# A four-stage graph network on one core: counting four tiles per product, the edge join moved to TensorE, score tables in pairs, and products of 3, 25, 48 and 65 rows filled to 128

## What was changed

Five things are changed together.

1. The histogram takes four tiles in one product (128 columns of `hot_hi` against 128 columns of `hot_lo`), without an inner loop. The four diagonal blocks of the result are added at the end with four identity products (`hist_folded`). The flag `unsorted` is read ahead of that.
2. The message stage loses `join` on VectorE. TensorE turns the edge rows and the gathered rows round one after the other into the same accumulation, eight identity products for a group where there were four.
3. `score_tables` runs in pairs with two buffers of `xs` and `Tt`; the copies out of PSUM are shared by VectorE (heads 0 and 2) and ScalarE (heads 1 and 3).
4. Operands of 3, 25, 48 and 65 rows (the bias rows, the running counts, the one-hot lines, `xsT` with `Wqk`, `uT` with `Wvo`) get 128 rows, the added ones set to zero once. The instructions that fill them write the same rows as before.
5. The semaphores of the square roots in the norms are shared between stages.

```diff
@@ sort_edges
-        CONSTS = 8
+        CONSTS = 10
...
+                c.inc(pool.memset(ident[:], 1.0))
...
-                        dve.wait_ge(hot_used, (i + k - 1) * HG)
+                        dve.wait_ge(hot_used, i + k - 1)
                         count_onehots(i + k, k)
-                dve.wait_ge(hot_used, TILES)
-                dve.tensor_copy(hist_sb[:], hist[:]).then_inc(hist_done, 1)
-
                 dve.wait_ge(falls_done, 1)
-                dve.tensor_scalar(unsorted[:], falls_ps[0:1, :], 1.0, None, ALU.min).then_inc(flag_ready, 1)
+                dve.tensor_scalar(unsorted[:], falls_ps[0:1, 0:1], 1.0, None, ALU.min).then_inc(flag_ready, 1)
+                dve.wait_ge(hot_used, TILES // HG)
+                dve.tensor_copy(hist_four[:], hist[:]).then_inc(hist_copied, 1)
+                dve.wait_ge(hist_folded, 1)
+                dve.tensor_copy(hist_sb[:], falls_ps[0:his, 1:]).then_inc(hist_done, 1)
...
                 def count_group(i, k, first=False):
                     pe.wait_ge(hot_ready, i * 4 + 4)
-                    for t in range(HU):
-                        ins = count_tile(k, t, first and t == 0)
-                    ins.then_inc(hot_used, HU)
-                    with pe.Fori(HU, HG - HU + 1, HU) as t:
-                        for j in range(HU):
-                            ins = count_tile(k, t + j)
-                        ins.then_inc(hot_used, HU)
+                    for t in range(0, HG, FOUR):
+                        ins = pe.matmul(hist[:], hot_hi[k][:, t:t + FOUR, :].rearrange("p t h -> p (t h)"), hot_lo[k][:, t:t + FOUR, :].rearrange("p t l -> p (t l)"),
+                                        start=first and t == 0, stop=False, skip_group_check=True)
+                    ins.then_inc(hot_used, 1)
...
+                for t in range(FOUR):
+                    ins = pe.matmul(falls_ps[0:his, 1:], ident[:, t * his:(t + 1) * his], hist_four[:, t * los:(t + 1) * los], start=(t == 0), stop=(t == FOUR - 1))
+                ins.then_inc(hist_folded, 1)
@@ load_shared
-    sb("Wvo", [D + 1, HEADS, D])
-    sb("Wqk", [D + 1, HEADS, D + 1])
+    sb("Wvo", [P, HEADS, D])
+    sb("Wqk", [P, HEADS, D + 1])
...
-    sb("We_bias", [BIAS_ROWS, J * D], BF16, stack=by_dst)
-    sb("Wm_bias", [BIAS_ROWS, J * D], BF16, stack=by_dst)
-    sb("ones_bias", [BIAS_ROWS, P], BF16, stack=by_dst)
+    sb("We_bias", [P, J * D], BF16, stack=by_dst)
+    sb("Wm_bias", [P, J * D], BF16, stack=by_dst)
+    sb("ones_bias", [P, P], BF16, stack=by_dst)
@@ edges_and_ranks
-        hot_line = [sb(f"hot_line{k}", [HL, J, P], F16) for k in range(4)]
+        hot_line = [sb(f"hot_line{k}", [P, J, P], F16) for k in range(4)]
...
-        base = pair("base", [HI, J + 1, LO])
-        parts = pair("parts", [HI, J + 1, 2, LO], F16)
+        base = pair("base", [P, J + 1, LO])
+        parts = pair("parts", [P, J + 1, 2, LO], F16)
...
-                    pe.matmul(base_ps, s["ident"][0:HI, 0:HI], before.unsqueeze(1).broadcast_to([HI, J + 1, LO]), start=True, stop=False, skip_group_check=True)
+                    pe.matmul(base_ps, s["ident"][:, 0:HI], before.unsqueeze(1).broadcast_to([P, J + 1, LO]), start=True, stop=False, skip_group_check=True)
...
-                        ins = pe.matmul(found_ps[:, t], hot_line[r % 4][0:HI, t, :], parts[r % 2][:, t], start=True, stop=True)
+                        ins = pe.matmul(found_ps[:, t], hot_line[r % 4][:, t, :], parts[r % 2][:, t], start=True, stop=True)
...
+                for padded in hot_line + base + parts:
+                    dve.memset(padded[:], 0.0).then_inc(started, 1)
@@ gather_sum (the message stage)
                 def flip(v, r, turn):
-                    pe.wait_ge(joined, v + 1)
-                    frm = got[r % GB]
+                    b = r % GB
+                    pe.wait_ge(attr_loaded[b], arrival(r, turn, 16))
                     wait(pe, turned_ready, v - 1)
+                    to = flipped[r % 2]
                     for t in range(J // 2):
-                        ins = pe.transpose(flipped[r % 2][:, t, :], frm[:, 2 * t:2 * t + 2, :].rearrange("p t f -> p (t f)"), s["ident"][:])
+                        pe.matmul(to[:, t, :], attr[b][:, 2 * t:2 * t + 2, :].rearrange("p t f -> p (t f)"), s["ident"][:], start=(t == 0), stop=False, skip_group_check=True)
+                    pe.wait_ge(arrived[b], arrival(r, turn, 16 * J))
+                    for t in range(J // 2):
+                        ins = pe.matmul(to[:, t, :], got[b][:, 2 * t:2 * t + 2, :].rearrange("p t f -> p (t f)"), s["ident"][:],
+                                        start=False, stop=(t == J // 2 - 1), skip_group_check=True)
                     ins.then_inc(flip_ready, 1)
...
-                def join(v, r, turn):
-                    b = r % GB
-                    dve.wait_ge(attr_loaded[b], arrival(r, turn, 16))
-                    dve.wait_ge(arrived[b], arrival(r, turn, 16 * J))
-                    dve.tensor_tensor(got[b][:], got[b][:], attr[b][:], ALU.add).then_inc(joined, 1)
...
-                        wait(sp, joined, u - GB + 1)
+                        wait(sp, flip_ready, u - GB + 1)
@@ score_tables
-        xs = sb("xs", [P, NG, D + 1])
+        xs = [sb(f"xs{k}", [P, NG, D + 1]) for k in range(2)]
-        xsT = sb("xsT", [D + 1, NG, P])
+        xsT = sb("xsT", [P, NG, P])
-        Tt = sb("Tt", [D + 1, NG * per_tile, HEADS, BY_SRC.width])
+        Tt = [sb(f"Tt{k}", [D + 1, NG * per_tile, HEADS, BY_SRC.width]) for k in range(2)]
...
+        BY_DVE, BY_ACT = (0, 2), (1, 3)
+            def copy_heads(eng, copy, heads, mine, i, k, n):
+                wait(eng, stored[k], n * 16)
+                for m, h in enumerate(heads):
+                    eng.wait_ge(t_ready, i * HEADS + h + 1)
+                    for b, (t0, t1) in enumerate(SPLIT):
+                        copy(Tt[k][:, t0 * per_tile:t1 * per_tile, h, :],
+                             t_ps[h % 2][:, b, 0:(t1 - t0) * P].rearrange("k (b n) -> k b n", n=BY_SRC.width)).then_inc(mine, 1)
...
+                def run(i, k, n):
+                    if not (known(i) and i == LAST):
+                        prepare(i + 1, 1 - k)
+                    copy_heads(dve, dve.tensor_copy, BY_DVE, dve_copied, i, k, n)
...
                     for h in range(HEADS):
-                        if h >= 2:
-                            pe.wait_ge(t_copied, (i * HEADS + h - 1) * 2)
+                        by, copied = ((0, dve_copied), (1, act_copied))[h % 2]
+                        wait(pe, copied, i * 4 + h // 2 * 2)
@@ attention_out
-        uT = [sb(f"uT{k}", [D + 1, HEADS, B, BY_SRC.width]) for k in range(2)]
+        uT = [sb(f"uT{k}", [P, HEADS, B, BY_SRC.width]) for k in range(2)]
...
+                for k in range(2):
+                    dve.memset(uT[k][:], 0.0).then_inc(cleared, 1)
...
-                        act.activation(uT[t % 2][:].rearrange("k h b n -> k b h n"), flipped[t % 2][:], ACT.Copy).then_inc(uT_ready, 1)
+                        act.activation(uT[t % 2][0:D + 1].rearrange("k h b n -> k b h n"), flipped[t % 2][:], ACT.Copy).then_inc(uT_ready, 1)
```

More of the change, by code:

```diff
@@ L132, in sort_edges @@
         HG = TILES // 16
-        HU = 8
+        FOUR = 4
         parts = {l.name: (sb(l.name + "_hi", [P, TILES], BF16), sb(l.name + "_lo", [P, TILES], BF16)) for l in LISTS}
@@ L148, in sort_edges @@
         ones_row = sb("ones_row", [1, P], F32)
-        hist = ps("hist", [his, los])
+        hist = ps("hist", [FOUR * his, FOUR * los])
+        falls_ps = ps("falls_ps", [P, 1 + los])
+        hist_four = sb("hist_four", [FOUR * his, FOUR * los], F32)
+        ident = sb("ident", [P, P], F32)
         hist_sb = sb("hist_sb", [his, los], F32)
@@ L172, in sort_edges @@
         hist_done = sem("hist_done")
+        hist_copied = sem("hist_copied")
+        hist_folded = sem("hist_folded")
         spilled = sem("spilled")
@@ L216, in _ @@
                 c.inc(pool.memset(ones_row[:], 1.0))
+                c.inc(pool.affine_select(out=ident[:], in_=ident[:], compare_op=ALU.is_equal, fill=0.0, base=0, pattern=[[-1, P]], channel_multiplier=1))
             @block.vector
@@ L392, in _ @@
             def _(pe):
-                def count_tile(k, t, first=False):
-                    return pe.matmul(hist[:], hot_hi[k][:, bass.ds(t, 1), :].squeeze(1), hot_lo[k][:, bass.ds(t, 1), :].squeeze(1), start=first, stop=False, skip_group_check=True)
                 def count_group(i, k, first=False):
                     pe.wait_ge(hot_ready, i * 4 + 4)
-                    for t in range(HU):
-                        ins = count_tile(k, t, first and t == 0)
-                    ins.then_inc(hot_used, HU)
-                    with pe.Fori(HU, HG - HU + 1, HU) as t:
-                        for j in range(HU):
-                            ins = count_tile(k, t + j)
-                        ins.then_inc(hot_used, HU)
+                    for t in range(0, HG, FOUR):
```

(85 more changed lines are left out.)

25 lines of the change are left out of this document (11 added, 14 removed).

## What the kernel has to compute

```python

# layer 0: sum of edge features into nodes, then a three-layer perceptron
agg = segment_sum(edge_attr, dst, N)
h = relu(concat([x, agg]) @ W0 + b0); h = relu(h @ W1 + b1); h = h @ W2 + b2
# layer 1: two mean aggregations (SAGE)
agg = segment_sum(h[src], dst) / maximum(cnt, 1)[:, None]
...
# layer 2: messages (GINE); only the second pair of weights reaches the output
ea  = silu(edge_attr @ We + be)
msg = silu(maximum(x[src] + ea, 0.0) @ Wm + bm)
agg = segment_sum(msg, dst, N)
...
# layer 3: attention over edges grouped by src, 4 heads
scores = einsum('ehd,ehd->eh', Q[src], K[tgt]) / 8 * node_vec[src][:, None]
attn = softmax of scores over the edges of one src
out  = segment_sum(V[tgt] * attn[:, :, None], src) @ Wo + bo
```

## Baseline

| what | value |
|---|---|
| median of 3 runs | 12989.49 us (12950.13 to 12993.52) |
| the profiled execution's own time | 13036.86 us |
| its span in the profile | 13035.0 us |
| TensorE matmul busy | 8044.5 us, 62% |
| VectorE busy | 6005.3 us, 46% |
| ScalarE busy | 1981.6 us, 15% |
| GpSimd busy | 8416.4 us, 65% |
| granted TensorE clock, mean | 0.595 |

### Profiler output for the unedited kernel

One profiled execution on the slowest core, in us unless ns is written; L12 is line 12 of the kernel. 1 busy time (PEld: TensorE's weight loads), 2 busy tenths in 40 slices (PEclk: granted clock), 3 DMA queues, 4 the chain that ended last, 5 costly groups with the idle time before them and its releaser, 6 DMA issues. The chain is left out here.

```text
span 13035.0 us, 182920 instructions
## 1 busy us (share of the span) xinstructions
PE 8044.5 (62%) x42379; PEld 7036.7 (54%) x42380; DVE 6005.3 (46%) x20709; ACT 1981.6 (15%) x5191; POOL 8416.4 (65%) x9107
## 2 busy tenths in 40 slices
PE   4399999984333334433333556666656677777768
PEld 3277777763333334333333555555552677777768
DVE  3377777774222223322222433333353555555544
ACT  0011111110000000000000011111100444444443
POOL 0077777745777775677777477777740777777761
PEclk9955555565555555555555555555555777777777
DMA  0222222211111111111111122212212222222252
GB/s 8 29 64 63 64 63 63 63 34 24 27 26 27 26 27 22 29 26 27 26 27 27 22 53 52 52 51 51 51 29 57 50 52 52 52 52 53 52 45 21
DMA packets 832526, 534.85 MB, mean 41 GB/s; under 512 B 512698, under 2 KB 654312, under 8 KB 830827
## 3 DMA queue, kind: packets, MB, share of 16 engines
q0 software_dynamic: 279040, 233.47, 10.0%
q1 hardware_dynamic: 552954, 295.63, 8.5%
HBM read 439.75 MB, written 88.35 MB: 41 GB/s over the span
## 5 line engine op out<-in xcount | busy, mean ns | idle before, releaser
L1931 POOL DMA_INDIRECT att_got<-rows,att_idx x2064 | 1963.9, 951 | 596.2 <-issue 553.1
L1261 POOL DMA_INDIRECT l_got<-rows,l_window x1664 | 1629.0, 979 | 503.7 <-issue 502.9
L937 POOL DMA_INDIRECT src_table<-l_row_window,l_at x1664 | 1595.4, 959 | 550.1 <-issue 477.0
L1261 POOL DMA_INDIRECT l1a_ring<-rows,l1a_window x1664 | 1571.7, 945 | 503.8 <-issue 496.8
L1261 POOL DMA_INDIRECT l1b_ring<-rows,l1b_window x1664 | 1571.6, 944 | 503.7 <-issue 497.5
L1307 PE MATMUL l1a_total<-l1a_ring,l1a_onehot 128*128 x3520 | 807.4, 421 | 1343.7 <-DMA l1a_ring<-rows,l1a_window 1340.1
L1307 PE MATMUL l1b_total<-l1b_ring,l1b_onehot 128*128 x3520 | 807.4, 421 | 1334.0 <-DMA l1b_ring<-rows,l1b_window 1330.2
L1307 PEld LDWEIGHTS l1a_total<-l1a_ring,l1a_onehot 128*128 128x128 f32 x3520 | 767.2, 330 | 1383.9 <-issue 1383.9
L1307 PEld LDWEIGHTS l1b_total<-l1b_ring,l1b_onehot 128*128 128x128 f32 x3520 | 767.2, 330 | 1374.1 <-issue 1374.1
L1962 PE MATMUL att_flipped<-ident,att_got 128*97 128x128 f32 x2064 | 442.6, 351 | 705.5 <-DMA att_got<-rows,att_idx 645.1
L1337 DVE TENSOR_TENSOR l1a_onehot<-dst_local,l1a_iota 128x1024 f32<-128x1024 f32 x220 | 268.5, 1221 | 1266.4 <-PE l1a_total L1307 1265.9
(11 more groups left out here) (385 smaller groups left out, 14556.9 us busy)
## 6 DMA issues: line engine op xcount, KB each, us to landing
att_Tt<-T SPq DMA_DIRECT2D x2064, 32.5 KB
ea<-l_made SPq DMA_DIRECT2D x208, 256.0 KB
l_attr<-ea SPq DMA_DIRECT2D x208, 256.0 KB
l_ring<-in_edge_attr_dram SPq DMA_DIRECT2D x207, 256.0 KB
att_got<-rows,att_idx POOLq DMA_INDIRECT x2064
src_table<-l_row_window,l_at POOLq DMA_INDIRECT x1664
l1a_ring<-rows,l1a_window POOLq DMA_INDIRECT x1664, 2.4
l1b_ring<-rows,l1b_window POOLq DMA_INDIRECT x1664, 2.4
```

The costliest lines, as they stand in the source:

```text
L937: pool.indirect_dma_start(src_table, bass.IndirectOffsetOnAxis(ap=at[r % 2][:, t:t + 1], axis=0), row_window[r // HALF][:, r % HALF * J + ...
L1261: pool.indirect_dma_start(to(r)[:, t, 0:D], None, rows, bass.IndirectOffsetOnAxis(ap=at, axis=0)).then_inc(arrived[r % GB], 16)
L1931: pool.indirect_dma_start(got[k][:, t, 0:D], None, rows, bass.IndirectOffsetOnAxis(ap=idx[k][:, t:t + 1], axis=0)).then_inc(gathered[k], 16)
```

## On the chip

The edit saved 2.4% of the run time.

The changed kernel took 12663.78 us in the median of 4 runs (12653.15 to 12672.23), against 12981.72 us (12950.13 to 12993.52) for the kernel before: ratio 0.9758, 95% interval 0.9739 to 0.9778, some 314 us faster. The result lies inside the predicted range, 54 us above the predicted time.

What follows compares the result with a forecast made beforehand. GpSimd's indirect DMAs were taken to bound the edge, gather, message and attention stages, TensorE the histogram. Terms: -182 - 95 - 57 - 35 - 15 + 5 = -379, so 12610 us; range 12530 to 12710.

Steps and rivals of the forecast that it cites:

- The -182: Histogram: a quarter of the products without the inner loop leaves VectorE's one-hots as the limit; -182 us.
- Score tables: Score tables: pairing removes most gaps, full rows lift the clock; about 150 us, -95; only 30 saved at 1.2 GHz.
- Message stage: Message stage: without VectorE's join an indirect DMA costs 945 ns on GpSimd instead of 979; -57 us.
- Edge stage: Edge stage: a higher TensorE clock returns half of GpSimd's 73 us idle beyond issue; -35 us.
- Last stage: Last stage: already near full clock at 0.87 with TensorE 96% busy; -15 us.
- Clearing: Clearing the padded buffers: adds about 5 us.
- The strongest way to a slower kernel: Message stage TensorE-bound at 1.2 GHz by eight flips: 416 us over 208 groups, about 13026 us; chance of slower 0.01.
- the two large terms: Histogram at -182 us and score tables at -95 us.

## Review

### Why the time came out as it did

**The main cause: the inner loop of the histogram is gone (about 184 of 314 us).** The prediction gave -182 us to the histogram, read from the time that VectorE waited for TensorE, and ascribed it to a quarter of the products and the missing loop together. The size was right (the trace shows -193 from first to last product, +6 up to the next stage); of the two reasons the number of products had no part. With one tile per product and 1,664 products as before, but with constant addresses and no loop, the kernel's ratio to the one before was 0.9858, 184 us less (158 to 210), and TensorE did 104 products in 2.95 us: the same as the 26 wide products (2.96 us). In the loop eight products took 1.56 us. Either form leaves TensorE waiting 84.4 us for VectorE's one-hots, which are then the limit, so the four-tile products and the fold bring nothing beyond the unrolling. The -182 did not hang on which of the two did it, since it was taken from VectorE's own pace.

The trace of the kernel before tells where a round's 1.56 us went. With constant addresses products start every 27 ns. In the loop they start 148 ns apart on average, with one register operation of 64 ns on TensorE's sequencer between every two, and from the last product of a round to the first of the next 526 ns pass, with a branch of mostly 215 ns in between. Of the 1.35 us by which a round is longer than eight products at 27 ns, 0.85 us lie between its products and 0.50 us at its end. The eight products ahead of each loop have constant addresses and start 27 ns apart, and the last of them sends the same signal as a round does; the next product starts 37 ns (median) after it, so the signal is not what held the others back. That is read from the records; no run removed the branch alone or the register operations alone. The Trainium skill, "TensorE: Matmul & The Clock Gate" (section "Wait — 56ns, not 53.3ns?"), states a floor of about 25 ns from start to start for short products; the 27 ns here agree with it, while the loop's 148 ns within a round are far above it.

**Score tables: predicted -95, measured -113 between the profiles and about -100 against the stage's usual length.** The prediction expected full rows to lift the clock and pairs to close gaps, and 150 us for the stage, which from 251 us would be -101 and not the -95 that it booked. Both halves of the mechanism were right; it erred on the pairs alone, to which it gave 30 us on the premise that the clock would stay at 1.2 GHz. The stage and its hand-over to attention took 290 us before, 224 with only the rows filled, 223 with only the pairs, 177 with both. The filled rows took the granted clock from 0.55 to 0.97, near the upper of its two levels (2.4 GHz), while TensorE was busy for just two thirds of the stage (118 of 178 us); with 65 rows it had been busy for four fifths and stayed mostly at 1.2 GHz. The pairs alone closed most of the gaps (TensorE busy for 157 of 182 us), with the clock at 0.70, and saved 45 to 67 us. The old form took 269 to 290 us in four executions, 279 on average, so the usual gain is nearer to 100 than to 113. The Trainium skill, "TensorE: Matmul & The Clock Gate" (section "What's actually happening"), ties the clock to how busy the engine has been. These runs show that the rows of the operands count as well: the same 420 products in the same form of the stage ran at 0.55 to 0.63 with 65 rows and at 0.97 with 128. Why zero rows do that no run here shows.

**Message stage: predicted -57, the kernel gained 25.** The prediction read 979 ns against 945 ns per indirect DMA and blamed VectorE's join. The cause was right, the size belongs to one execution. With the join alone removed the kernel was 25 us faster (12 to 38). An issue on GpSimd is stretched from 0.945 to about 1.42 us (median) when it begins while VectorE adds two 128x512 f32 tiles in SBUF, from 45 ns after the start of the addition on; an addition that nobody reads does the same. In the profiled execution of the kernel before this happened 124 times (57 us), in two others with the same join 46 and 48 times (22 us). The step that failed is the size: the prediction took one profile's 124 of 208 groups for the usual number, and a single profile cannot tell. The Trainium skill, "SBUF — State Buffer" (section "Who interferes with whom"), says that a VectorE instruction with two SBUF inputs contends with a GpSimd instruction that reads SBUF. For the additions the traces agree: 124, 48, 46 and 12 issues were stretched beside them, and none without one; the issue reads its indices from SBUF. For VectorE's one-hot compares they do not: these have two SBUF inputs too (128x1024 results, f32), and with the join removed 205 issues of the message stage began during a compare, none of them longer than 0.98 us. Here the measurement decides; what sets the two instructions apart no run shows.

**Edge stage: predicted -35, measured -4. This step failed.** The prediction had itself named GpSimd as the engine that sets the pace here, and still credited a faster TensorE. It saw TensorE 95% busy at 1.2 GHz and GpSimd idle for 73 us beyond "issue", and expected a higher clock to give half of that back. The clock did rise, from 0.50 to 0.67, and TensorE's busy time fell from 2077 to 1685 us, yet the stage kept its length: 2168 and 2164 us, and 2167 in the changed kernel with every operand back at its 3 to 65 rows. The 73 us were misread. The gap between two indirect DMAs is 0.30 us whatever ends it:

```profile
811.81 0.96 POOL L950 DMA_INDIRECT src_table<-l_row_window,l_at  x1 [0.30 <-issue]
813.07 0.96 POOL L950 DMA_INDIRECT src_table<-l_row_window,l_at  x1 [0.30 <-DVE l_at L1087]
814.34 0.96 POOL L950 DMA_INDIRECT src_table<-l_row_window,l_at  x1 [0.30 <-issue]
```

In 2000 us of the kernel before (700 to 2700 us; waits by line and releaser: total, times, longest), the waits for VectorE's `l_at` came to 41.4 us in 136 gaps, 0.30 us each and none over 0.3, so they are the ordinary gap under another name:

```profile
POOL src_table L937 <- issue: 450.6, 1426, 2.4
POOL src_table L937 <- DVE l_at L1072: 41.4, 136, 0.3
```

Most of the rest of the 73 us is one wait at the start of the stage, before the first place is known:

```profile
673.57 1.20 POOL L937 DMA_INDIRECT src_table<-l_row_window,l_at  x1 [27.40 <-DVE l_at L1072]
```

From then on GpSimd issued almost back to back, one indirect DMA every 1.26 us, and a faster TensorE had nothing to return.

**Last stage: predicted -15, -22 between the profiles, and no run shows that the filled rows caused it.** With 65 rows it took 178 us at a clock of 0.98 in two executions (the changed kernel with short rows, and the kernel before with the histogram unrolled), 188 us at 0.93 in three and 200 us at 0.87 in the profile of before; with filled rows 178 us, in one. The profile of before was its slowest case. That the sign and nearly the size came out is luck.

**Clearing: predicted +5.** VectorE's zeroing took 65.5 us in all before and 71.1 us after. How much of the 5.6 us lies on the path was not separated; the stretch that holds most of it grew by 6.3 us.

**The strongest way to a slower kernel**, TensorE bound in the message stage by its eight identity products per group at 1.2 GHz, did not come near: with the join removed and the rows short, TensorE was busy 1728 of 2078 us at a clock of 0.64, and 503.0 of GpSimd's 503.8 us of idle time were ended by "issue".

**The sum.** The terms as the runs support them are -184 (histogram with its hand-over), -100 (score tables), -25 (message) and -4 (edges), -313 in all, against 314 measured. That they meet within 1 us is chance: the first term alone is known to about 26 us either way. The forecast of -379 was too large because the edge term had no ground, and the message and last-stage terms took one execution's size for the usual one. All three erred to the same side, and the range held because the two large terms were sound and it was wide enough for the rest.

### What to carry to other kernels

Before making products wider, take short ones out of a register-addressed loop: here that alone cut each from 195 to 28 ns, and the sequencer's own instructions, found by the source line of the product, show what stood between them. A wait row counts as recoverable only by what its gaps exceed the engine's ordinary gap; divide total by count first. Where a stage depends on how two engines' operations happen to meet, or on the share of time at full clock, take its size from several executions before putting it in a sum.

### What the runs showed of the hardware that was not expected

- 104 bf16 products of 128x32 by 32 columns took 2.95 us, and 26 of 128x128 by 128 columns 2.96 us.
- Products with register addresses started 148 ns apart, with a register operation of 64 ns between every two; with constant addresses 27 ns apart.
- An indirect DMA's issue on GpSimd is stretched by about 0.47 us when it begins 45 ns or more after the start of a VectorE addition of two f32 tiles in SBUF. When it begins within the first 44 ns, or ahead of the addition, it keeps its 0.945 us, and the addition takes up to 0.77 instead of 0.69 us. One-hot compares with both inputs in SBUF stretched no issue.
- In the score tables 128 rows instead of 65, with 63 of them zero, raised the granted clock from 0.55 to 0.97 with the same 420 products. In the last stage, TensorE busy 95% of the time, 65 rows reached 0.98.
